# Toeplitz groups past the fourth loaded in four transfers of 32 partitions, without the columns that are zero in every group

## The diff under test

Groups 0 to 3 are loaded as before, with one DMA of 128 partitions. From group 4 on a group comes in four DMAs of 32 partitions, on the same queue and with the same semaphore, which counts 64 a group instead of 16. The part that begins at partition `first` leaves out its first 96 - `first` columns, 96, 64, 32 and 0 of the 256: they are zero in every group, and the four loads of 128 partitions have filled them with zeros in each tile of the ring.

```diff
-        RING = 4
+        RING, PART = 4, 32
...
                 reach(sp, y_done, g - RING + 1)
-                rows = bass.AP(d["kpad"].tensor, g * (GB * (P + S)) + 1, [[1, P], [P + S, GB], [1, S]])
-                sp.dma_start(tt[turn], rows).then_inc(t_loaded[turn], 16)
+                if isinstance(g, int):
+                    rows = bass.AP(d["kpad"].tensor, g * (GB * (P + S)) + 1, [[1, P], [P + S, GB], [1, S]])
+                    sp.dma_start(tt[turn], rows).then_inc(t_loaded[turn], 16)
+                    return
+                for first in range(0, P, PART):
+                    zero = P - PART - first
+                    rows = bass.AP(d["kpad"].tensor, g * (GB * (P + S)) + 1 + first + zero, [[1, PART], [P + S, GB], [1, S - zero]])
+                    sp.dma_start(tt[turn][first:first + PART, :, zero:S], rows).then_inc(t_loaded[turn], 16)
...
-                pe.wait_ge(t_loaded[turn], 4 * (g - turn) + 16)
+                pe.wait_ge(t_loaded[turn], 4 * (P // PART) * (g - turn) + 16)
```

## The computation

```python
# L1_attn, x and z are [B, 256, L]; B = 32, L = 256
x = silu(causal_conv(x, conv_w, taps=4) + conv_b[None, :, None])
k = _s4d_kernel(log_dt, log_A_real, A_imag, C_re, C_im, L)      # [256, L]
y = irfft(rfft(x, n=2 * L) * rfft(k, n=2 * L), n=2 * L)[..., :L]  # y[t] = sum over s <= t of k[t - s] * x[s]
y = y + x * D[None, :, None]
y = y * silu(z)
return einsum('bhl,dh->bld', y, W_out)
```

## Baseline

| | |
|---|---|
| time, median of 3 runs | 1593.69 us (1591.01 to 1597.82) |
| the profiled execution: time | 1595.42 us |
| the profiled execution: span | 1593.6 us |
| TensorE busy (matmul) | 1451.5 us, 91% |
| VectorE busy | 1003.2 us, 63% |
| ScalarE busy | 649.1 us, 41% |
| GpSimd busy | 470.8 us, 30% |
| queue with the loads and stores that SyncE and others issue (q1) | 135.32 MB, 30.1% of 16 engines' span |

### Profiler output for the unedited kernel

How to read it: one execution, slowest core, us unless ns; L and a number is a source line. 1 busy time by engine, 2 the same in 40 slices (tenths; PEclk the granted TensorE clock), 3 DMA queues, 4 the chain that set the end, 5 groups by cost and what they waited for, 6 DMA issues and landing times. The chain is left out here.

```text
span 1593.6 us, 39634 instructions
## 1 busy us (share of the span) xinstructions
PE 1451.5 (91%) x12324; PEld 1267.1 (80%) x12325; DVE 1003.2 (63%) x2278; ACT 649.1 (41%) x1413; POOL 470.8 (30%) x708
## 2 busy tenths in 40 slices
PE   0899999999999999999994999664899999999898
PEld 0688888888888888888884888553799999998787
DVE  3788778788788887887872688211344444444356
ACT  1344445445354444544542223111344444444365
POOL 1312122122221221222211177671133333333332
PEclk9999999999999999999997999899899999999999
DMA  7223233332333333323325234999411111111186
GB/s 262 54 78 91 73 89 86 86 89 74 91 93 79 86 79 91 94 73 91 84 77 169 75 119 137 360 363 275 140 47 47 47 50 47 47 48 48 35 243 180
DMA packets 180978, 175.11 MB, mean 110 GB/s; under 512 B 25687, under 2 KB 155482, under 8 KB 180698
## 3 DMA queue, kind: packets, MB, share of 16 engines
q1 hardware_dynamic: 148754, 135.32, 30.1%
q10 hardware_dynamic: 23736, 21.70, 4.3%
q0 software_dynamic: 8448, 17.58, 3.1%
HBM read 84.45 MB, written 48.12 MB: 83 GB/s over the span
## 5 line engine op out<-in xcount | busy, mean ns | idle before, releaser
L751 DVE TENSOR_TENSOR probs<-bank_s,decay 128x768 f32<-128x768 f32 x256 | 235.8, 952 | 7.1 <-PE bank_s L518 6.4
L1378 POOL DMA_INDIRECT scratch_shares<-slot_result,slot_home x136 | 130.2, 958 | 297.4 <-DVE slot_home L1354 292.4
L518 PE MATMUL bank_s<-q_roped,k_roped 64*128 64x256 f32 (+1 forms) x2048 | 205.2, 340 | 5.7 <-DVE q_roped L762 5.7
L518 PEld LDWEIGHTS bank_s<-q_roped,k_roped 64*128 64x128 f32 x2048 | 168.5, 189 | 36.4 <-issue 8.4
L530 PE MATMUL bank_av<-probs,v_rows 128*64 128x256 f32 (+1 forms) x2048 | 194.7, 332 | 0.2 <-ACT attn_outT L644 0.2
L640 ACT ACTIVATE head_rows<-bank_q 128x512 f32<-128x512 f32 x160 | 95.7, 598 | 200.1 <-PE bank_q L497 195.7
L1357 DVE TENSOR_TENSOR slot_rowsT_low<-bank_rowsT,slot_rowsT_high 128x128 fp32r<-128x128 f32 x136 | 39.7, 292 | 208.3 <-ACT slot_rowsT_high L1333 208.3
L530 PEld LDWEIGHTS bank_av<-probs,v_rows 128*64 128x64 f32 x2048 | 126.8, 136 | 53.1 <-issue 0.4
L1329 ACT ACTIVATE silu_a<-bank_a 128x448 f32<-128x448 f32 x136 | 74.0, 544 | 220.1 <-PE bank_g L1286 220.1
L962 POOL DMA_INDIRECT scratch_slot_in<-h_rows,slot_of_choice x128 | 127.9, 999 | 85.1 <-DVE slot_of_choice L1110 46.4
L1308 PE MATMUL bank_result<-w2T,hiddenT 112*128 x1088 | 145.8, 277 | 5.7 <-issue 5.4
(11 more groups left out here) (264 smaller groups left out, 3216.8 us busy)
## 6 DMA issues: line engine op xcount, KB each, us to landing
head_turned<-head_rows SPq DMA_DIRECT2D x640, 64.0 KB, 2.0
toeplitz<-scratch_kpad SPq DMA_DIRECT2D x24, 1024.0 KB, 10.8
scratch_slot_in<-zero_rows SPq DMA_DIRECT2D x34, 264.0 KB, 3.0
slot_rows<-scratch_slot_in SPq DMA_DIRECT2D x136, 66.0 KB, 1.9
taps_then_toeplitz<-scratch_kpad SPq DMA_DIRECT2D x8, 1024.0 KB, 11.4
expert_shares<-scratch_shares SPq DMA_DIRECT2D x32, 256.0 KB, 4.1
scratch_x2T<-x2T SPq DMA_DIRECT2D x32, 128.0 KB, 1.8
scratch_x2T_high<-x2T_back_high SPq DMA_DIRECT2D x32, 128.0 KB, 1.8
```

The lines of the kernel that those rows point to most:

```text
L518: last = t.matmul(bank_s[j][:, h, c * S:c * S + S - c * P], kf[par][r, u // 2, c * P:(c + 1) * P], qs[u][r, j, c * P:S], start=True, stop= ...
L751: v.tensor_tensor(pp[u % 2][:, j], bank_s[j][:, :, 0:SCW], decay[:, 2 * u + j], ALU.mult).then_inc(mask_ready, 1)
L1378: g.indirect_dma_start(d["shares"], bass.IndirectOffsetOnAxis(ap=home[at][:, 0:1], axis=0), orow[ring][:], None).then_inc(stored[ring], 16)
```

## On the chip

New time over old: 1.012, so slower.

The changed kernel takes 1612.47 us (median of 4 runs, 1610.24 to 1617.66) where the kernel before takes 1592.35 us beside it: ratio 1.012, 95% interval 1.0106 to 1.0134, so 20 us are lost.

The account below looks back on a forecast made before the run. Transfers were taken to bound the Toeplitz stage. A group was to take 4.16 us, partly hidden to 3.9, 0.53 more than before; 28 times gave plus 15 us, 1608 us, range 1578 to 1619.

Parts of the forecast that it names:

- transfers, and not TensorE, set the pace of this stage: Stage multiplying 32 Toeplitz groups: products start 3.37 us apart, paced by the loads' transfers, with TensorE needing about 2.76 us.
- 2.83 for the transfers: Toeplitz loads: a cut group with its share of other traffic, 1.01 MB, takes 2.83 us at the rate of before.
- 2.76 us for TensorE and its waits: Toeplitz products: the last follows 2.76 us after the one before, once transfers have slackened; taken as TensorE's need.
- the bytes left out are worth 15 us if the rate stays: Toeplitz loads: 28 groups cut from 1024 to 832 KB would give back 15 us at the rate of before.
- a block of 32 partitions is slower: Toeplitz loads: each transfer writes 32 partitions; at 205 GB/s, 0.852 MB take 4.16 us, adding 22 us over 28 groups.
- short bursts of 64 KB elsewhere in the kernel: Lone 32-partition transfers: 0.2 us slices read 164 and 154 GB/s, or 205 and 123; stores just ahead held about 300.
- the way to a faster kernel that the forecast named: Toeplitz loads: backlog spreads quarters over all paths into SBUF; 2.83 us a group, 1579 us; faster by over 0.5%: chance 0.30.
- The pace of 3.9 us: Toeplitz stage: 3.9 us a group expected after the change, 0.53 more than before.
- the 15 forecast: Toeplitz stage: 0.53 us more a group, 28 times, adds 15 us, which nothing downstream hides.
- the backlog would bring 4.16 us a group down to 3.9: Toeplitz loads: with up to three groups queued, DMA engines work on different quarters, hiding part of the 4.16 us.
- the scatters' bytes, counted in for the wide transfers (1.01 MB a group): Toeplitz stage: other traffic's share made a group 1.01 MB at the old rate; the 32-partition price used 0.852 MB.
- four issues cost 2.44 us and stay below either pace: Issuing a group's four loads: expected to cost 2.44 us, as where the kernel already turns rows in parts of 32 partitions.

## Review

### Why the prediction was right

The main cause of the 20 us is where the transfers write. Each of the four new ones writes 32 neighbouring partitions, and a queue of such transfers moved 225 GB/s, with no other traffic beside it, where the wide transfers moved 339 (5.42 MB in 16 us). So the groups, though cut from 1024 to 832 KB, came 3.93 us apart where they had come 3.35. A pair of kernels shows it: with two transfers of 64 partitions a group the kernel took 1610 us when each was a block and 1579 us when one took the even and one the odd partitions.

- That transfers, and not TensorE, set the pace of this stage: right. With the same bytes in one wide transfer the products came 2.77 us apart and the kernel took 1577.8 us; the forecast had 2.83 for the transfers. It had 2.76 us for TensorE and its waits, read from one interval, and that was too much: in the same kernel two groups came as little as 2.23 us apart. The outcome did not depend on it.
- That the bytes left out are worth 15 us if the rate stays: right, 16 us measured with one wide transfer.
- That a block of 32 partitions is slower: right. It was read from short bursts of 64 KB elsewhere in the kernel, at up to 205 GB/s in a slice. Those could have been mere latency, which was the way to a faster kernel that the forecast named; the queue full of blocks showed 217 GB/s over the stage and 225 without scatters. That a slice of a short burst came so near to the rate of a full queue is in part luck.
- The pace of 3.9 us: measured 3.93, and 18.1 us for the stage against the 15 forecast. The time, 1608 against 1612.5, is in the range.
- That the backlog would bring 4.16 us a group down to 3.9 by putting DMA engines on different quarters: not shown. Packets for both halves of the partitions were in flight at once for 92% of the time from 1005 to 1080 us, so the mixing did come. But no run has blocks of 32 without it, so what it gave can't be told from a block's own rate that was taken too low: the 217 GB/s measured in place of 205 give 3.93 us with nothing taken off for mixing. More mixing did give more: with the blocks in the order 0, 64, 32, 96 (98% of the time) the kernel took 1601.0 us.
- That the scatters' bytes, counted in for the wide transfers (1.01 MB a group), could be left out for the blocks (0.852 MB): a term put at nothing without a reason. It was small: the Toeplitz queue moved 12.64 MB from 1000 to 1060 us, 211 GB/s, with scatters beside it and 225 without them.
- That four issues cost 2.44 us and stay below either pace: mis-sized. In the changed kernel they took 3.9 us, but by waiting for the queue. With four parts of 32 that each took every fourth partition, where nothing else held them, a group's four took 3.28 us with the loop, and the kernel 1591.3 us. That is above the 2.83 us at which the faster outcome was priced, at 1579 us. Whether issues of blocks would have cost as much is not shown: one took as little as 0.32 us.

The Trainium skill, page "SBUF — State Buffer", section "Door 1: The DMA port swizzle", says that partitions 0 to 63 reach no more ports than 0 to 31, eight of sixteen, and puts their limit at about 218 GB/s. The runs here come near it: 222 and 217 GB/s over the stage, and 225 in the stretch without scatters. The same page of the Trainium skill, section "Can I just issue two DMAs to hit both halves?", gives 6% for two transfers at once, one on either half, over a single one. The runs here agree in kind: the changed order gained 8% in DMA rate (264 to 284 GB/s from 1000 to 1060 us). That section of the Trainium skill also says that the only way to all 16 ports is one transfer that spans all 128 partitions. The measurement decides: two transfers of 64 partitions each, even and odd, moved 311 GB/s of loads (18.68 MB in 60 us), about as much as one wide transfer with the same bytes (18.85 MB).

What stays open: how much the lower TensorE clock added. In the changed kernel it was 0.82 from 1040 to 1080 us; with two blocks of 64 it was 0.91 and the time was 1610 us all the same. The DMA engines were at 90% or more in every slice from 1000 to 1100 us, so the loads were not held up by a slower TensorE. It is a small part at most, but no run isolates it. Open as well is why packets for both halves at once still moved 225 GB/s and no more.

### What to carry to other kernels

Before a large load is cut to save bytes, look at which partitions each piece writes: blocks of 32 or 64 neighbours cost a third of the rate here, more than the 19% of bytes they saved. Where the loads are the limit, save bytes inside a transfer that spans all partitions (here 16 us by dropping columns for all of them, though the kernel needs some of those), or spread each piece over them. Then count the issues: with spread pieces they took some 0.8 us each, and four a group were the next limit.

### What the runs showed of the hardware

- With the same packets, issues and bytes, the DMA engines moved 280 GB/s in all with blocks of 64 partitions and 361 with even and odd ones: which partitions a transfer writes made the difference.
- The mean busy share of the 16 DMA engines, in which packets in flight at once count each, said nothing of it: 1.11 at 263 GB/s and 1.08 at 359.
- In the changed kernel an issue's length was a wait and not a cost: for the same 32-partition block 0.99 us with 832 KB a group and 1.18 with 1024 KB. With spread parts the sign of a true cost was the exact repeat, 13.11 us for 16 issues, with holes in the DMA rate.
- The order of the same four transfers moved the kernel by 11 us, and in the better order the time varied by 16 us over ten runs.
- In the changed kernel packets for both halves of the partitions were in flight at once all the time from 1090 to 1110 us, and the rate was 225 GB/s, where wide transfers moved 339.
